# Attention's output projection in three passes of rounded parts, on one Trainium2 core

## Chip, core and metric

The kernel runs on one core of one Trainium2 chip (trn2). The metric is the device time of one execution in microseconds, lower is better. It is one fused kernel: eight sequences of 512 tokens pass through two attention layers, and then through a mixture of experts. Everything is float32 in and out.

## The reference, cut to what matters

`hidden` is (8, 512, 256), 4,096 tokens in all. Everything in attention is done per sequence (batch b); `_layernorm`, `rmsnorm`, `rope` and `qk_norm` are the usual ones.

```python
def sdpa(q, k, v, mask):
    scores = einsum('bhqd,bhkd->bhqk', q, k) / sqrt(HD)      # 16 heads of 16, 4 kv heads
    probs = softmax(where(mask, scores, -1e30))
    return einsum('bhqk,bhkd->bhqd', probs, v)

x = _layernorm(hidden)
x = x + merge_heads(sdpa(..., causal)) @ g_wo                # global layer, 256 x 256
x = x + merge_heads(sdpa(..., causal & window 64)) @ l_wo    # local layer, 256 x 256
x = hidden + _layernorm(x)
out = x + _layernorm(ffn(_layernorm(x)))                     # 8 experts, top 2, F = 1024
```

The change is in how the two products `@ g_wo` and `@ l_wo` are formed.

## The kernel before

**Stages.** Attention with the router runs to about 640 us, the experts to about 1290 us, a last stage with the final layer norm to the end. Each stage is a block in which every engine has a queue of its own, written out in order; engines meet only at semaphores, and the next stage starts when all are through.

**Items and halves.** Attention handles 16 items `ITEMS[k] = (layer, batch)`: k = 0 to 3 are global layers, then local and global alternate to k = 11, then k = 12 to 15 are local. The loop of every engine runs over halves k = -2 to 16, and within a half over steps s. A half of a global item has 20 steps (called wide here: `WIDE`), one of a local item 12 (`NARROW`, and `ENDING` for k from 13 on). In half k an engine works on several items at once: the scores and exponentials of item k, the rest of item k-1, the projections of item k+2, and the router's flow of an earlier batch (`tail_flow`). At which step something is done is written in the tables `WIDE`, `NARROW`, `ENDING`; all engines go by the same tables.

**Scores.** At even steps TensorE forms two score chunks (`score_chunk`, L625 and L632, a 128x1024 bank each, two banks). Chunk c waits for the exponential of chunk c-2. ScalarE takes one exponential per step (`exp_chunk`, L839) and then whatever the tables put at this step: the high parts of the next item's q and k (`split_parts`, L871), the copy of the turned x to xT (L899), values and squares (L884, L888), and the short logarithms and exponentials of the norms (L857, L859). `pv_unit` (L692) multiplies by V.

**From OP to OT.** When a group g of four heads is done, VectorE's `normalise` transposes it (L1047), forms the reciprocals (L1051), scales (L1055), and after every second group transposes again into OT (L1059). The second of these two transposes of item k-1 comes at step 0 of half k, behind TensorE's last `pv_unit` of that item.

**Projection.** `project_out(k-1, u)` (L713) waits for OT and forms two units u of four float32 products each, 128 columns of OT against WO (128x256). Each is recorded as two loads and two products. The units stand at steps 4 and 6 of a wide half, 9 and 10 of a narrow one, 2 and 4 of an ending one. VectorE adds the result to Hs (`residual`, L1065), which releases the PSUM bank. All small results of TensorE share three PSUM banks in one ring (`bank_table`), so a bank that VectorE releases late delays the next user.

**Restack.** The high and low parts of q and k (L871 on ScalarE, `low_part` L1037 on VectorE; q and k of item k+1, at the steps "split": 2, 3, 5 in a wide half, 1, 1, 2 in a narrow or ending one) are written by SyncE's queue to DRAM (L473, L476) and read back as KS and QS (L498, L502). The scores of the next half wait for these.

**Setup.** SyncE's queue loads WO in 16 pieces (L462). GpSimd sets VA and KS (L577 to L586) and then adds the two halves of the rotation (L594) for each item, the first in half -2.

## Time and profile before

| | us |
|---|---|
| median of 3 runs (1324.15 to 1332.99) | 1329.32 |
| profiled execution | 1336.67 |
| its span, first to last instruction | 1334.9 |
| busy TensorE products | 1147.7 |
| busy TensorE weight loads | 966.8 |
| busy VectorE | 862.4 |
| busy ScalarE | 602.9 |
| busy GpSimd | 244.0 |
| busy products, loads and VectorE, ScalarE from 100 to 500 us | 366.7, 238.9, 276.6, 272.2 |

The last row is the stretch of attention in which all eight sequences are under way. Products are pipelined, so a busy TensorE need not be at its peak. In rows of a timeline the first number is the start in us from the span's start, the second the time from the first start to the last end of the merged instructions (x says how many); a number in brackets is idle time of the engine before it and what ended it, where "issue" stands for nothing that the profile shows. PE is the TensorE product, PEld its weight load, DVE VectorE, ACT ScalarE, POOL GpSimd, SPq SyncE's queue. A row of busy time by stretch has: length, busy us and count of PE, PEld, DVE, ACT, POOL, then the granted clock, the share of the DMA engines and GB/s.

### The profile page before, as it was taken

To read this page: it belongs to the slowest core of one execution; us is meant where nothing else is said; L and a number is where in the kernel's file an instruction comes from. 1 tells how busy PE (TensorE), PEld (TensorE's weight loads), DVE (VectorE), ACT (ScalarE), POOL (GpSimd) and SP (SyncE) were. 2 spreads that over 40 slices of the span, in tenths; PEclk is the share of its full clock that TensorE was granted. 3 is DMA by queue.
4 is the path that set the end of the run, shared out by engine and by line. 5 is a ranking of instruction groups with operands and counts; after the bars stand their busy time and mean duration, and the time that the engine had idled before them with its cause. 6 is when DMAs were issued, how large, how long until landed. Compare 5 with 4: busy or idle time off the path is not lost. (4 is left out here: it accounts for less than half of the span.)

```text
span 1334.9 us, 30068 instructions
## 1 busy us (share of the span) xinstructions
PE 1147.7 (86%) x9450; PEld 966.8 (72%) x9451; DVE 862.4 (65%) x2462; ACT 602.9 (45%) x1195; POOL 244.0 (18%) x219
## 2 busy tenths in 40 slices
PE   3799999898989997773299999999999999999960
PEld 2455566565656565553299999999999999999950
DVE  4655566776767677554466766757586767667537
ACT  4467775766666665431222423323232424233225
POOL 4111111122121313223201111111111111111110
PEclk9799999998999998885599999999999999999985
DMA  3587668788786868836813324151424242241216
GB/s 105 142 200 181 157 161 188 174 192 202 170 211 160 217 154 210 228 115 241 279 40 85 71 39 127 32 127 29 116 33 102 55 99 61 32 127 33 34 19 250
DMA packets 106230, 173.35 MB, mean 130 GB/s; under 512 B 9968, under 2 KB 74224, under 8 KB 102000
## 3 DMA queue, kind: packets, MB, share of 16 engines
q1 hardware_dynamic: 91504, 149.73, 42.9%
q0 software_dynamic: 13440, 17.97, 8.1%
q10 hardware_dynamic: 1152, 4.19, 0.8%
q8 instruction: 44, 0.72, 0.2%
q14 instruction: 90, 0.74, 0.2%
HBM read 112.69 MB, written 59.16 MB: 129 GB/s over the span
## 5 line engine op out<-in xcount | busy, mean ns | idle before, releaser
L1369 PE MATMUL HB<-hx,hi 128*128 128x256 f32 x1152 | 326.4, 283 | 2.3 <-DVE lx L1488 2.3
L1369 PE MATMUL HB<-lx,hi 128*128 128x256 f32 x1152 | 322.6, 280 | 0.0
L1369 PE MATMUL HB<-hx,lo 128*128 128x256 f32 x1152 | 322.6, 280 | 0.0
L839 ACT ACTIVATE probs<-SC 128x1024 f32<-128x1024 f32 (+2 forms) x288 | 252.1, 904 | 145.9 <-PE SC L625 87.4
L1457 ACT ACTIVATE gate_s<-HB 128x256 f32<-128x256 f32 x288 | 107.9, 382 | 347.3 <-PE HB L1369 340.5
L1519 DVE TENSOR_TENSOR prod<-gate_s,HB 128x256 f32<-128x256 f32 x288 | 120.8, 420 | 155.9 <-ACT gate_s L1457 110.5
L1369 PEld LDWEIGHTS HB<-hx,hi 128*128 128x128 f32 x1152 | 219.2, 190 | 2.7 <-DVE lo L1474 2.7
L1369 PEld LDWEIGHTS HB<-lx,hi 128*128 128x128 f32 x1152 | 217.8, 189 | 0.0
L1369 PEld LDWEIGHTS HB<-hx,lo 128*128 128x128 f32 x1152 | 217.5, 189 | 0.0
L1331 POOL DMA_INDIRECT ys<-ysb,dest_u x72 | 113.5, 1577 | 535.2 <-ACT ysb L1441 508.5
L1379 PE MATMUL YB<-hi,hh 128*128 128x256 f32 x576 | 162.3, 282 | 3.6 <-DVE lh L1523 3.1
L1379 PE MATMUL YB<-hi,lh 128*128 128x256 f32 x576 | 160.1, 278 | 0.0
L1379 PE MATMUL YB<-lo,hh 128*128 128x256 f32 x576 | 159.9, 278 | 0.0
L625 PE MATMUL SC<-QS,KS 128*128 128x256 f32 x608 | 122.7, 320 | 33.4 <-ACT probs L839 17.3
L625 PEld LDWEIGHTS SC<-QS,KS 128*128 128x128 f32 x608 | 97.6, 202 | 63.0 <-issue 32.1
L692 PE MATMUL OP<-probs,VA 128*32 128x192 f32 (+4 forms) x2048 | 143.2, 400 | 0.0
L1523 DVE TENSOR_TENSOR lh<-prod,hh 128x256 fp32r<-128x256 f32 x288 | 122.6, 426 | 9.8
L594 POOL TENSOR_TENSOR R<-R,T 128x320 f32<-128x320 f32 x64 | 55.3, 864 | 370.6 <-DVE T L1019 370.6
L1047 DVE STREAM_TRANSPOSE turned<-OP 128x512 f32<-128x512 f32 x64 | 45.7, 714 | 107.7 <-PE OP L692 107.6
L1379 PEld LDWEIGHTS YB<-hi,hh 128*128 128x128 f32 x576 | 108.6, 189 | 6.6 <-DVE lh L1523 6.2
L1379 PEld LDWEIGHTS YB<-lo,hh 128*128 128x128 f32 x576 | 108.7, 189 | 0.0
L1379 PEld LDWEIGHTS YB<-hi,lh 128*128 128x128 f32 x576 | 108.1, 188 | 0.0
(157 smaller groups left out, 1633.4 us busy)
## 6 DMA issues: line engine op xcount, KB each, us to landing
QS<-q_stack SPq DMA_DIRECT2D x64, 512.0 KB, 10.4
KS<-k_stack SPq DMA_DIRECT2D x64, 384.0 KB, 8.5
raw<-in_w SPq DMA_DIRECT2D x96, 256.0 KB, 3.3
q_stack<-hl_q SPq DMA_DIRECT2D x64, 256.0 KB
xg<-xs SPq DMA_DIRECT2D x38, 260.0 KB, 3.0
k_stack<-hl_k SPq DMA_DIRECT2D x32, 256.0 KB
ys<-pads SPq DMA_DIRECT2D x1, 4352.0 KB, 15.6
Hs<-in_x SPq DMA_DIRECT2D x8, 512.0 KB, 9.0
```

What stands on the lines that cost most here:

```text
L594: nc.gpsimd.tensor_tensor(R[:, t, :], R[:, t, :], T2[:, t % 2, :], ALU.add).then_inc(rot_ready, 1)
L625: return mm(spread(out[:, at:at + 1], [[stride, HPG], [1, 64]]), KS[:, g, version, kt * P:(kt + 1) * P], spread(q, [[S, HPG], [1, 64]]), s ...
L692: last = mm(OP[32 * h:32 * h + 32, kt * P:kt * P + w], VA[k % VRING][:, kt, g, :], weights(k, g, kt, h), start=(kt == 0 and l == 0), stop= ...
L839: return nc.scalar.activation(spread(probs[:, 0, at:at + 1], dst), spread(SC[c % 2][:, 512 * bank:512 * bank + 1], src), ACT.Exp, scale=SCALE)
L1047: v.transpose(turned[:, :], OP[:, :]).then_inc(op_read, 1)
L1331: nc.gpsimd.indirect_dma_start(dram["ys"], bass.IndirectOffsetOnAxis(ap=dest_u[:, s, m:m + 1], axis=0), ys[:, s, m, :], None, compute_op=A ...
L1369: last = mm(out, w[:, a, c], x[:, s, a, :], start=(a == 0 and p == 0), stop=(a == DH - 1 and p == 2))
L1379: last = mm(YB[s][:, m, :], h[:, k, m * P:(m + 1) * P], w[:, f, :], start=(f == 0 and m == 0 and p == 0), stop=(f == FC - 1 and m == MT // ...
L1457: nc.scalar.activation(gate_s[:, k, :], HB[k][:, 0:MT], ACT.Silu).then_inc(silu_done, 1)
L1519: v.tensor_tensor(prod[:, k, :], gate_s[:, k, :], HB[k][:, MT:2 * MT], ALU.mult).then_inc(gated, 1)
L1523: v.tensor_tensor(lh[:, k, :], prod[:, k, :], hh[:, k, :].bitcast(F32), ALU.subtract).then_inc(h_lo, 1)
```

## The change

- WO and OT are split into a rounded high part and a low part, both of type float32r: WH, WO for the weights; OH, OT for the activations. One float32 product becomes three float32r ones: high x high, low x high, high x low. The low x low product is left out. A unit has 12 products in place of 4.
- The weights are split once, at the start, by GpSimd: two copies and two subtracts of 128x512, behind its setup of KS.
- In each half, ScalarE copies the whole of OR (128x1024, the item's output, what OT was) to OH. This stands at step 1, behind the exponential of this step, and waits for VectorE's second transpose and for the two units of the item before (OH is one buffer). VectorE subtracts OH from OR into OT at step 2, ahead of all else at this step. The projection waits for the latter.
- OR and OT, and WR and WO, lie at the same addresses. To make room, buffers of the tile table and of the setup now lie where others end their life; no instruction is added or taken away by that.

```diff
--- before.py
+++ after.py
@@ -227,13 +227,8 @@
     nt = sb("nt", [P, E])
     ends = sb("ends", [P, E])
     upto = sb("upto", [P, E, E])
...
+    past, of_past = A["past"], A["of_past"]
+    expert_f, first_f, row_f, fresh_f, live_f = (A["by_tile"][:, n, :] for n in range(5))
     round_f = sb("round_f", [P, 1])
     steps = Steps(dve, done, 99, 0)
 
@@ -307,17 +302,21 @@
         zeros_b = sb("zeros_b", [P, 32], BF16)
 
         W = [sb(f"W{l}", [P, DH, NPROJ]) for l in range(2)]
-        WO = [sb(f"WO{l}", [P, KVH // 2, D]) for l in range(2)]
+        with nc.sbuf_tensor("WR0", [P, KVH // 2, D], F32) as WR0, nc.sbuf_tensor("WR1", [P, KVH // 2, D], F32) as WR1:
+            WR = (WR0, WR1)
+        WO = [sb(f"WO{l}", [P, KVH // 2, D], F32R) for l in range(2)]
+        WH = [sb(f"WH{l}", [P, KVH // 2, D], F32R) for l in range(2)]
         gate = sb("gate", [P, DH, E])
         normw = sb("normw", [P, 2, DH])
-        down = sb("down", [P, DH, LAT])
-        up = sb("up", [LAT, 2 * KVH * HD])
-        downT = sb("downT", [LAT, DH, P])
 
         Hs = sb("Hs", [P, HRING, TT, D])
         xT = sb("xT", [P, DH, S])
         R = sb("R", [P, TT, NQK])
+        with nc.sbuf_tensor("past", [P, NT1, E], F32) as A["past"], nc.sbuf_tensor("by_tile", [P, 5, NT1], F32) as A["by_tile"]:
+            pass
         T2 = sb("T2", [P, 2, NQK])
+        with nc.sbuf_tensor("of_past", [P, NT1, E], F32) as A["of_past"]:
+            pass
         SQ = sb("SQ", [P, 2, NQK])
         SS = sb("SS", [P, TT, H + KVH])
         RL = sb("RL", [P, TT, H + KVH])
@@ -332,7 +331,10 @@
         turned = sb("turned", [P, S])
         both = sb("both", [P, S])
         inv = sb("inv", [P, S // 32])
-        OT = [sb(f"OT{n}", [P, KVH // 2, S]) for n in range(2)]
+        with nc.sbuf_tensor("OR0", [P, KVH // 2, S], F32) as OR0, nc.sbuf_tensor("OR1", [P, KVH // 2, S], F32) as OR1:
+            OR = (OR0, OR1)
+        OT = [sb(f"OT{n}", [P, KVH // 2, S], F32R) for n in range(2)]
+        OH = sb("OH", [P, KVH // 2, S], F32R)
         st = sb("st", [P, TT, 6])
         mv = sb("mv", [P, TT, 2])
         vv = sb("vv", [P, TT])
@@ -341,6 +343,9 @@
         rr1 = sb("rr1", [P, 2, TT])
 
         Xres = sb("Xres", [P, TT, D])
+        with nc.sbuf_tensor("down", [P, DH, LAT], F32) as down, nc.sbuf_tensor("up", [LAT, 2 * KVH * HD], F32) as up, \
+                nc.sbuf_tensor("downT", [LAT, DH, P], F32) as downT:
+            pass
         Ff = sb("Ff", [P, 2, TT, XW])
         bias2 = sb("bias2", [P, TT])
         FT = sb("FT", [P, DH, S])
@@ -392,6 +397,7 @@
         k_stacked = [sem(f"k_stacked{g}") for g in range(KVH)]
         q_stacked = [sem(f"q_stacked{g}") for g in range(KVH)]
         scored, exped, pv_done = sem("scored"), sem("exped"), sem("pv_done")
+        wo_split, ot_turned, ot_high = sem("wo_split"), sem("ot_turned"), sem("ot_high")
         op_read, sums_inv, scaled, ot_done = sem("op_read"), sem("sums_inv"), sem("scaled"), sem("ot_done")
         xres_in = sem("xres_in")
         var2_ready, ln2_done, rstd2_ready = sem("var2_ready"), sem("ln2_done"), sem("rstd2_ready")
@@ -431,6 +437,13 @@
 
         def bank(key):
             return PR[BANK[key][0]]
+
+        order = [(k, s) for k in HALVES for s in range(steps(k))]
+        turned_at = {(i, g): n for n, (k, s) in enumerate(order) for i, g, _ in after(k, s, (TT - 1,)) if g == KVH - 1}
+
+        def outputs(k, s, behind):
+
+            return [ig for ig, n in turned_at.items() if order[min(n + behind, len(order) - 1)] == (k, s)]
 
         @block.sync
         def _(sp):
@@ -459,7 +472,7 @@
                 for h in range(HPG):
                     for n in range(2):
                         row = 32 * h + HD * n
-                        sp.dma_start(WO[l][row:row + HD, :, :], v[h, n]).then_inc(wo_in, 16)
+                        sp.dma_start(WR[l][row:row + HD, :, :], v[h, n]).then_inc(wo_in, 16)
             load_x(1)
             load_x(2)
 
@@ -584,6 +597,13 @@
                 nc.gpsimd.tensor_copy(KS[row:row + 64, g, 1:, :].rearrange("p v (t k) -> p v t k", t=TT),
                                       spread(const[row:row + 64, at:at + 1], [[P, 4], [0, TT], [1, P]])
                                       ).then_inc(setup_g, 1)
+
+            pool.wait_ge(wo_in, 16 * 4 * HPG)
+            for l in two:
+                nc.gpsimd.tensor_copy(WH[l][:, :, :], WR[l][:, :, :]).then_inc(wo_split, 1)
+                pool.wait_ge(wo_split, 2 * l + 1)
+                nc.gpsimd.tensor_tensor(WO[l][:, :, :], WR[l][:, :, :], WH[l][:, :, :].bitcast(F32),
+                                        ALU.subtract).then_inc(wo_split, 1)
 
             def half(k):
                 at = places(k)
@@ -705,13 +725,14 @@
             def project_out(k, u):
                 l, key = ITEMS[k][0], ("wo", k, u)
                 if k == 0 and u == 0:
-                    pe.wait_ge(wo_in, 16 * 4 * HPG)
-                pe.wait_ge(ot_done, 2 * (k + 1))
+                    pe.wait_ge(wo_split, 4)
+                pe.wait_ge(ot_done, k + 1)
                 pr = open_bank(pe, key)
                 for j in range(2):
                     for m in range(KVH // 2):
-                        last = mm(pr[:, D * j:D * (j + 1)], OT[k % 2][:, m, (2 * u + j) * P:(2 * u + j + 1) * P],
-                                  WO[l][:, m, :], start=(m == 0), stop=(m == KVH // 2 - 1))
+                        for p, (o, w) in enumerate(((OH, WH), (OT[k % 2], WH), (OH, WO))):
+                            last = mm(pr[:, D * j:D * (j + 1)], o[:, m, (2 * u + j) * P:(2 * u + j + 1) * P],
+                                      w[l][:, m, :], start=(m == 0 and p == 0), stop=(m == KVH // 2 - 1 and p == 2))
                 done(last, key)
 
             def turn(k, f):
@@ -892,6 +913,12 @@
                 for s in range(steps(k)):
                     if 0 <= k < NK:
                         exp_chunk(k, s)
+                    for i, g in outputs(k, s, 1):
+                        for u in two:
+                            if i > 0:
+                                act.wait_ge(*filled(("wo", i - 1, u)))
+                        act.wait_ge(ot_turned, 2 * i + 2)
+                        nc.scalar.activation(OH[:, :, :], OR[i % 2][:, :, :], ACT.Copy).then_inc(ot_high, 1)
                     if k + 2 < NK and s == at["turned"]:
                         for f in range(DH if at is not WIDE else 1):
                             key = ("turn", k + 2, f)
@@ -1051,12 +1078,16 @@
                 v.reciprocal(inv[:, :], blocks[:, :, HD]).then_inc(sums_inv, 1)
                 dve.wait_ge(sums_inv, 4 * k + g + 1)
                 if g % 2 == 0 and not first:
-                    dve.wait_ge(ot_done, 2 * k + g // 2)
+                    dve.wait_ge(ot_turned, 2 * k + g // 2)
                 v.tensor_tensor(filled_, blocks[:, :, 0:HD], spread(inv[:, 0:1], [[1, S // 32], [0, HD]]),
                                 ALU.mult).then_inc(scaled, 1)
                 if g % 2:
                     dve.wait_ge(scaled, 4 * k + g + 1)
-                    v.transpose(OT[k % 2][:, g // 2, :], both[:, :]).then_inc(ot_done, 1)
+                    v.transpose(OR[k % 2][:, g // 2, :], both[:, :]).then_inc(ot_turned, 1)
+
+            def output_low(k, g):
+                dve.wait_ge(ot_high, k + 1)
+                v.tensor_tensor(OT[k % 2][:, :, :], OR[k % 2][:, :, :], OH[:, :, :].bitcast(F32), ALU.subtract).then_inc(ot_done, 1)
 
             def residual(k, u):
                 b, key = ITEMS[k][1], ("wo", k, u)
@@ -1151,6 +1182,8 @@
             def half(k):
                 at = places(k)
                 for s in range(steps(k)):
+                    for i, g in outputs(k, s, 2):
+                        output_low(i, g)
                     for i, g, _ in after(k, s, (TT - 1,)):
                         normalise(i, g)
                     if k + 2 < NK and s == at["turned"]:
```

## Rows read from the trace of the kernel before

**Rows 1.** The page, 40 slices of 33.4 us: granted TensorE clock, tenths of full speed

```profile
PEclk9799999998999998885599999999999999999985
```

**Rows 2.** Waits of 0 to 560 us: us in total, times, longest us

```profile
ACT probs L839 <- PE SC L625: 74.1, 48, 5.4
ACT probs L839 <- PE SC L632: 54.4, 37, 3.1
PE SC L625 <- ACT probs L839: 11.7, 10, 3.2
```

**Rows 3.** Timeline of projection units (start us, us, work), and a stretch of the experts

```profile
131.49 1.89 PE L713 MATMUL PR<-WO,OT 128*128 128x256 f32 x8
...
604.75 3.76 PE L713 MATMUL PR<-WO,OT 128*128 128x256 f32 x8
...
700.00:760.00 60.00, 59.56 (x511) 59.15 (x510) 39.64 (x105) 21.51 (x52) 11.61 (x8) 1.00 0.34 82
```

**Rows 4.** Groups by form (busy us, mean ns) and L1080's tile (ns min/median/max)

```profile
L1418 ACT ACTIVATE hi<-raw 128x512 fp32r<-128x512 f32 x96 | 53.4, 621 | 57.4 <-PE YB L1379 57.4
...
L1080 DVE TENSOR_TENSOR Xres<-Xres,Ff x8: 1225/1713/1722, 245.2 to 618.6; 128x1024 f32<-128x1024 f32 x8
```

**Rows 5.** Timeline, start of half 2, a wide one

```profile
122.73 2.85 ACT L839 ACTIVATE probs<-SC 128x1024 f32<-128x1024 f32 x3
...
127.01 1.03 ACT L839 ACTIVATE probs<-SC 128x1024 f32<-128x1024 f32 x1 [1.43 <-PE SC L632]
...
127.59 0.71 DVE L1059 STREAM_TRANSPOSE OT<-both 128x512 f32<-128x512 f32 x1
...
128.41 1.01 ACT L839 ACTIVATE probs<-SC 128x1024 f32<-128x1024 f32 x1
...
129.54 0.30 PEld L625 LDWEIGHTS SC<-QS,KS 128*128 128x128 f32 x2 [0.25 <-issue]
```

**Rows 6.** Timeline, the same place in the first and last of seven wide halves

```profile
92.44 0.71 DVE L1059 STREAM_TRANSPOSE OT<-both 128x512 f32<-128x512 f32 x1
92.51 1.02 ACT L839 ACTIVATE probs<-SC 128x1024 f32<-128x1024 f32 x1 [2.61 <-PE SC L632]
...
428.22 1.02 ACT L839 ACTIVATE probs<-SC 128x1024 f32<-128x1024 f32 x1 [1.41 <-PE SC L632]
428.36 0.71 DVE L1059 STREAM_TRANSPOSE OT<-both 128x512 f32<-128x512 f32 x1
```

**Rows 7.** Timeline, VectorE at the start of the narrow halves 4 and 6

```profile
195.72 0.71 DVE L1059 STREAM_TRANSPOSE OT<-both 128x512 f32<-128x512 f32 x1
...
196.36 0.64 DVE L1037 TENSOR_TENSOR hl_k<-PR,hl_k 64x512 fp32r<-64x512 f32 x1
...
262.18 0.71 DVE L1059 STREAM_TRANSPOSE OT<-both 128x512 f32<-128x512 f32 x1
...
264.81 0.67 DVE L1037 TENSOR_TENSOR hl_k<-PR,hl_k 64x512 fp32r<-64x512 f32 x1
```

**Rows 8.** TensorE's first product of half 5, QS loads, and busy time behind it

```profile
QS<-q_stack SPq DMA_DIRECT2D x64, 512.0 KB, 10.4
...
216.83 0.48 PE L625 MATMUL SC<-QS,KS 128*128 128x256 f32 x2 [1.78 <-issue]
...
218.00:222.00 4.00, 4.00 (x44) 2.70 (x44) 1.25 (x3) 1.52 (x2) 0.00 (x0) 0.57 1.07 216
```

**Rows 9.** Timeline, transpose and projection in the ending halves 13 and 16

```profile
496.71 0.71 DVE L1059 STREAM_TRANSPOSE OT<-both 128x512 f32<-128x512 f32 x1
...
499.33 1.97 PE L713 MATMUL PR<-WO,OT 128*128 128x256 f32 x8
...
599.22 1.99 PE L713 MATMUL PR<-WO,OT 128*128 128x256 f32 x8 [1.02 <-DVE OT L1059]
```

**Rows 10.** Timeline of GpSimd, last setup instruction and first of the steady work

```profile
16.86 1.88 POOL L584 CAST KS<-const 64x2048 fp32r<-64x2048 f32 x1
27.21 0.85 POOL L594 TENSOR_TENSOR R<-R,T 128x320 f32<-128x320 f32 x1 [8.46 <-DVE T L1019]
```

More of the change, by code:

```diff
@@ L229, in tile_table @@
     upto = sb("upto", [P, E, E])
-    past = sb("past", [P, NT1, E])
-    of_past = sb("of_past", [P, NT1, E])
-    expert_f = sb("expert_f", [P, NT1])
-    first_f = sb("first_f", [P, NT1])
-    row_f = sb("row_f", [P, NT1])
-    fresh_f = sb("fresh_f", [P, NT1])
-    live_f = sb("live_f", [P, NT1])
+    past, of_past = A["past"], A["of_past"]
+    expert_f, first_f, row_f, fresh_f, live_f = (A["by_tile"][:, n, :] for n in range(5))
     round_f = sb("round_f", [P, 1])
```

## The prediction

> **What bounds the kernel now.** I read the page first. The clock row of the 40 slices [rows 1] shows full or nearly full clock up to slice 15 (about 500 us), a low stretch to about 665 us (the end of attention and the change of stage), full clock through the experts. The change touches only the first part, attention, which ends near 640 us. The experts start from attention's last scatter, so whatever attention gains or loses moves the end one for one.
>
> Within attention the pace is set by a loop between TensorE and ScalarE: a pair of score chunks needs the exponentials of the pair before. The waits of the first 560 us say so from both sides [rows 2]: ScalarE's exponentials wait for scores (74.1 and 54.4 us), and score products wait for exponentials (11.7 us in ten pieces at L625 alone). So the products come a little before the exponentials in the mean, and TensorE is the nearer bound, but at some steps of a half it is ScalarE that is late. Queues are worked through in order, so a wait in ScalarE's queue holds the exponentials behind it. That is the place to look at, for the change puts one into each half.
>
> **TensorE's part.** A unit of `project_out` is 4 float32 products, each two records: 8 records of 256 columns. From the first start to the last end they take 1.89 us, the last one 0.38, so the pitch is (1.89 - 0.38)/7 = 0.216 us and a unit 1.73 us [rows 3]. The new unit is 12 products of the kind that the experts run back to back: 511 in 60 us, pitch 0.117 us [rows 3], so 1.41 us. Saved per unit: 0.32 us at full clock. At half clock passes take twice as long (the last unit takes 3.76 us for its 8 records [rows 3]), so about 0.65 us is saved. Over 32 units, three of them slow, this is 29 x 0.32 + 3 x 0.65 = 11 us. By the Trainium skill (FP8 and Floating Point Precision, TensorE Precision Notes) a true float32 product is four passes through the array, and by its page TensorE: Matmul & The Clock Gate (Back-to-back issue gap) a 256-column pass is 256/2.4 + 2.5 = 109 ns; by that estimate a new unit would be 1.31 us and 32 units would save 3 us more than by the row. The sum goes by the row.
>
> **The two new steps.** ScalarE forms the high part: 128x1024 from SBUF. The nearest rows are the 128x512 copy of the experts, 0.62 us mean, and the 128x1024 exponential, 1.02 us [rows 4, 5]; bounds 0.95 and 1.2 (twice the half-size row), and I take 1.0, since the large form pays the fixed part once. VectorE forms the low part, 128x1024 with two SBUF inputs: the add of that very shape takes 1.22 to 1.71 us [rows 4]; I take 1.25, near the low end, since VectorE's other forms are steady, and 1.7 as the other end. The Trainium skill (GPSIMD Engine Reference, Key points) has a VectorE instruction with two SBUF inputs contend with GpSimd for SBUF; by it the low part would take the longer time wherever GpSimd works beside it, and as far as the spread of these eight adds goes the trace agrees; at 1.7 the four ending halves would be 1.8 us longer. Over 16 items that is 16 us on ScalarE and 20 us on VectorE, neither of which is full. What counts is where they stand. ScalarE takes the high part at step 1 of a half, behind exponential 1 and **behind the wait for the second transpose of OT**, ahead of this step's splits and of exponential 2.
>
> **Wide halves (k = 1, 2, 3, 5, 7, 9, 11).** Take k = 2 [rows 5]. Exponential 1 ends at 125.58. The transpose that ScalarE will wait for starts at 127.59 and lasts 0.71. Today exponential 2 has started by then, at 127.01. In its new place it starts at 127.59 + 0.71 + 1.0 = 129.30: 2.3 us later. The high-part split and exponential 3 follow it directly, so they shift as much. Has TensorE slack? Score chunk 5 needs exponential 3, which ends at 128.41 + 1.01 = 129.42, and the chunk starts at 129.54 after a short wait: none. So TensorE loses the whole shift there. The first of the seven halves (k = 1) has transpose 92.44 and exponential 92.51, the last (k = 11) 428.36 and 428.22 [rows 6]; the same reading over all seven gives transpose minus exponential from -0.07 to +0.58, sum 1.5. Lost: 7 x 1.71 + 1.5 = 13.5 us. Given back by 14 faster units: 4.5. Net +9.0. If the copy costs 0.95 or 1.2, this is +8.6 or +10.4. VectorE's low part comes behind it but is ready before TensorE asks at steps 4 and 6, so it costs nothing there (if the cover went, it would cost its 1.25).
>
> **Narrow halves.** Here the splits of q and k, too, stand behind the wait. For k = 4 the transpose starts at 195.72, so the copy ends near 197.43 and the split of k near 198.0; its low part starts today at 196.36 [rows 7], so the restack to DRAM and the next half are +1.7. For k = 6 (and 8, 10, 12 alike) VectorE is held up by the router's work: the k split would be there at 262.18 + 0.71 + 1.0 + 0.6 = 264.5, the low part starts at 264.81 today anyway [rows 7]: +0.1 at most. Does the faster projection help here? It comes at the end of the half, and the next half opens with a wait of TensorE of 1.78 us that is no engine's [rows 8]: the reload of QS and KS, issued behind the restack. So the gain of these units only lengthens that wait. Narrow halves: +1.7 + 4 x 0.1 = +2.1.
>
> **Ending halves (13 to 16).** Here the projection stands at step 2, the step of the low part, so both new operations lie bare in front of it. k = 13: transpose 496.71, copy to 498.4, two splits to 499.5, exponential 2 to 500.4, the last split and the low part around 502.1, projection at 502.2 in place of 499.33 [rows 9]: +2.9, less 0.65 for two units: +2.2. k = 14 by the same reading +0.7, k = 15 +0.4 (its second unit runs at half clock and gives 0.65 back). k = 16: TensorE starts the moment OT is there, at 599.22 [rows 9], now 1.0 + 1.25 us later; less 0.32 and 0.65: +1.3. Sum +4.6.
>
> **Setup.** GpSimd splits WO: two casts and two subtracts. Its queue is empty from 16.86 + 1.88 = 18.7 to 27.21 [rows 10]; by its own rates there (64x2048 cast 1.88, 128x320 add 0.85) a cast is 0.5 and a subtract 1.4, together 3.8 us. Hidden, with 4.7 us to spare; all four exposed at most if the weights came after 23 us. Renamed buffers and moved table tiles run nothing new.
>
> **The clock.** TensorE's idle stretches grow where it already idles most. After the 1.78 us wait the granted clock is 0.57 for 4 us [rows 8], which costs 4 x 0.43 = 1.7 us. The new stalls (1.6 and 0.9 us close together in k = 2 and 3, less elsewhere) may bring from none to six more such stretches, 0 to 10 us; I take one: +1.7.
>
> **Sum.** 9.0 + 2.1 + 4.6 + 1.7 = +17.4, call it 17 us: the profiled execution's 1336.7 us would become 1353.6. The median of the runs shown is 1329.3, 0.6% below it, so I predict 1346.
>
> **Rivals.** A: the work is hidden. ScalarE is busy only two thirds of attention, and if its wait falls where exponentials have slack, only the faster products are left: -11 at full effect, -8 with the share of the narrow halves lost to the reload: 1318 to 1321. It decides once exponential 3 may come 2.3 us later without a product waiting. Against it stands that chunk 5 starts 0.1 us behind exponential 3 [rows 5]. B: partial absorption. TensorE catches up later in a wide half (its waits for xT, the splits), half of the 13.5 goes: +6 to +10 without clock loss, 1331 to 1340. C: the clock falls in most of the wide halves and in the ending ones (4 to 6 stretches): +22 to +26, 1351 to 1356. In its favour: the clock fell right behind a gap of this size there [rows 8]; against it, that in k = 2 the stall is in two pieces with work between. D: the low part takes 1.7 us and delays the splits behind it, so the restack of all narrow halves and the ending projections come 0.5 us later: 4 x 0.5 + 1.8 = +4, 1350, inside the forecast's spread.
>
> **Chances.** Forecast 0.45, C 0.2, B 0.25, A 0.1. About 1% (13 us) is what a measurement of this kernel can tell from no change. The forecast lies 17 us out with some 5 of uncertainty, so 0.35 of its 0.45 is over 1%; with C 0.55 slower. Same: the rest of the forecast, B and a little of A, 0.38. Faster: 0.07. The range leaves out most of A and the far end of C: 1331 to 1358.
>
> **What would show it.** Right: in k = 2 exponential 2 starts about 1.7 us after the start of OT's second transpose, score chunks 4 and 5 wait for ScalarE in each wide half, the wait of score products for exponentials at L625 rises from 11.7 us by 10 or more, units of `project_out` are at 1.4 us, the experts' stage is as long as before. Wrong: the high-part copy starts late or takes 1.5 us, chunk 5 no later than before relative to its half, or the stage of the experts changed. More low digits in the clock row before 500 us speak for C.

## The result and the profile after

| | before | after |
|---|---|---|
| median, us (4 runs each, same chip) | 1329.99 (1324.15 to 1332.99) | 1365.55 (1364.64 to 1372.61) |
| ratio, 95% interval | | 1.0274 (1.0242 to 1.0306) |
| profiled execution, span | 1334.9 | 1364.6 |
| granted clock, mean | 0.936 | 0.929 |
| end of attention (last write of the slot table, `pad_i`) | 634.8 | 666.0 |
| experts, first to last product | 660.1 to 1288.5 | 689.6 to 1318.7 |

The kernel is slower by 35.6 us in the median (2.7%), by 29.7 us in the two profiled executions. The forecast was +17 us, with an upper end of 1358. So the direction is right and the size is missed by half. The rest of this document works with the profiled +31.2 us at the end of attention; most of the other 6 us of the median is that the profiled execution of before (1336.67) lay 6.7 us above 1329.99, and that of after 0.9 us above its median.

The page of the kernel after, its totals, clock row and exponentials (line L860 is L839 of before):

```profile
PE 1148.9 (84%) x9578; PEld 971.1 (71%) x9579; DVE 884.2 (65%) x2478; ACT 616.0 (45%) x1211; POOL 250.0 (18%) x223
...
PEclk9799999999999999786589999999999999999985
...
L860 ACT ACTIVATE probs<-SC 128x1024 f32<-128x1024 f32 (+2 forms) x288 | 251.6, 902 | 116.3 <-PE SC L645 70.2
```

Against [rows 1] the clock row shows the low digits of the ending halves and little else: what happened ahead of 500 us is too fine for slices of 34 us. The experts last about as long as before (629.1 us against 628.4). All of the loss lies in attention.

The waits of 0 to 600 us of the kernel after (us in total, times, longest us), which answer to [rows 2]:

```profile
ACT probs L860 <- PE SC L645: 62.6, 42, 5.3
ACT probs L860 <- PE SC L652: 45.7, 30, 4.7
ACT OH L921 <- DVE OR L1086: 44.2, 15, 5.0
...
PE SC L645 <- ACT probs L860: 19.7, 17, 3.5
...
PE SC L652 <- ACT probs L860: 13.9, 17, 1.4
```

ScalarE now stands 44.2 us in front of its new copy, 2.9 us per item. Its waits for scores fell by 20.2 us (128.5 to 108.3), and TensorE's waits for exponentials at L645 rose from 11.7 to 19.7. Up to 590 us, the place that 560 had before, both waits of TensorE for exponentials are already as large; the one at L652 was 7.3 us before (L632) and is 13.9. This is what a loop of two engines looks like when the second one gets work and a wait put in.

Groups by form, 0 to 600 us, kernel after:

```profile
L734 PE MATMUL PR<-WH,OH 128*128 128x256 f32 x116 | 35.7, 308 | 3.1 <-DVE OT L1090 2.0 <-DVE hl_q L1064 1.1
...
L1090 DVE TENSOR_TENSOR OT<-OR,OH 128x1024 fp32r<-128x1024 f32 x15 | 18.1, 1204 | 1.2 <-ACT OH L921 1.2
...
L921 ACT ACTIVATE OH<-OR 128x1024 fp32r<-128x1024 f32 x15 | 15.9, 1057 | 44.2 <-DVE OR L1086 44.2
```

The copy takes 1.06 us (taken: 1.0), the low part 1.20 (taken: 1.25), steadily: over all 16 items 1.19 to 1.23.

The timeline of half 2 in the kernel after, the place of [rows 5] (start us, us, work, idle before and its releaser):

```profile
131.30 0.71 DVE L1086 STREAM_TRANSPOSE OR<-both 128x512 f32<-128x512 f32 x1
...
132.13 1.06 ACT L921 ACTIVATE OH<-OR 128x1024 fp32r<-128x1024 f32 x1 [2.83 <-DVE OR L1086]
133.09 1.01 ACT L860 ACTIVATE probs<-SC 128x1024 f32<-128x1024 f32 x1
...
134.02 1.22 DVE L1090 TENSOR_TENSOR OT<-OR,OH 128x1024 fp32r<-128x1024 f32 x1
...
134.15 0.50 PE L652 MATMUL SC<-QS,KS 128*128 128x512 f32 x1 [1.41 <-ACT probs L860]
...
134.47 1.00 ACT L860 ACTIVATE probs<-SC 128x1024 f32<-128x1024 f32 x1
...
135.62 0.64 PE L645 MATMUL SC<-QS,KS 128*128 128x256 f32 x2 [0.74 <-ACT probs L860]
```

Exponential 2 starts 133.09 - 131.30 = 1.79 us after the transpose, where 1.71 was forecast. TensorE then stands 1.41 and 0.74 us for chunks 4 and 5. The mechanism is there as described.

What was not described stands right behind it. Windows of the kernel after, then of the kernel before at the same places (us, then PE, PEld, DVE, ACT, POOL busy with instructions, granted clock, DMA share, GB/s):

```profile
132.40:135.80 3.40, 1.25 (x8) 0.80 (x6) 3.30 (x11) 3.40 (x5) 0.00 (x0) 0.99 0.58 122
135.80:139.20 3.40, 3.40 (x17) 1.73 (x17) 0.72 (x2) 2.38 (x5) 0.00 (x0) 0.50 0.17 40
```

```profile
128.70:132.10 3.40, 3.33 (x25) 2.18 (x23) 2.79 (x11) 2.84 (x6) 0.00 (x0) 1.00 0.73 149
...
132.10:135.50 3.40, 3.40 (x29) 2.51 (x29) 1.55 (x3) 2.80 (x4) 0.00 (x0) 1.00 0.29 78
```

The two waits and the score products between them leave TensorE busy for 1.25 of 3.40 us. Then the granted clock is 0.50 (the 1.2 GHz level) for 3.4 us, in which 17 products run where before ran 29. In half 3 the same comes at 173.3 us, in half 9 at 381.5.

Not every slow stretch lies behind this gap. The kernel of before has a wait of TensorE ahead of each wide half from 5 on that no engine ends; the forecast takes it for the reload of q and k, and it is called the reload wait here. The starts of half 7, before and after, and the stretch behind it in the kernel after:

```profile
285.13 0.48 PE L625 MATMUL SC<-QS,KS 128*128 128x256 f32 x2 [1.60 <-issue]
```

```profile
229.94 0.47 PE L645 MATMUL SC<-QS,KS 128*128 128x256 f32 x2 [3.04 <-issue]
...
301.46 0.48 PE L645 MATMUL SC<-QS,KS 128*128 128x256 f32 x2 [2.07 <-issue]
...
303.00:306.40 3.40, 3.40 (x51) 2.21 (x43) 1.06 (x3) 1.15 (x2) 0.00 (x0) 0.50 1.03 208
```

The first row of the kernel after is the start of half 5. These waits ahead of halves 5, 7, 9 and 11 were 1.78, 1.60, 1.70 and 1.71 us and are 3.04, 2.07, 2.17 and 2.23. Before, a slow stretch followed one of the four, after it follows three.

The length of each half (first exponential to first exponential of the next), after minus before, with the stretches at half clock that begin in it (before / after; one that begins at the end of a half runs on into the next). Half 16 is counted from the end of the last exponential, its half clock to the end of attention:

| stretch | change, us | half clock, us |
|---|---|---|
| up to the first exponential (56.2, 58.4) | +2.2 | |
| half 0 | +0.6 | 0 / 0 |
| wide 1, 2, 3 | +0.9, +3.3, +3.3 | 3.4, 0, 0 / 3.4, 3.4, 3.4 |
| wide 5, 7, 9, 11 | +3.0, +2.0, +4.1, +3.2 | 3.4, 6.8, 3.4, 3.4 / 6.8, 6.8, 6.8, 6.8 |
| narrow 4, 6, 8, 10, 12 | +2.9, +0.3, -0.6, -0.8, -0.3 | 0 / 0 |
| ending 13, 14, 15, 16 | +2.6, +0.8, -0.3, +4.2 | 61.6 / 73.0 |
| sum | +31.2 | |

### The profile page after: what moved, and what is told of

It reads as the page before. It is cut to its first block and busy times, and to the rows that moved or that the text cites. A ratio compares the mean times of both kernels' runs of the same rounds, so it can differ in the third digit from the quotient of the medians.

```text
span 1364.6 us, 30375 instructions
## 1 busy us (share of the span) xinstructions
PE 1148.9 (84%) x9578; PEld 971.1 (71%) x9579; DVE 884.2 (65%) x2478; ACT 616.0 (45%) x1211; POOL 250.0 (18%) x223
## 5 line engine op out<-in xcount | busy, mean ns | idle before, releaser
L860 ACT ACTIVATE probs<-SC 128x1024 f32<-128x1024 f32 (+2 forms) x288 | 251.6, 902 | 116.3 <-PE SC L645 70.2
L645 PE MATMUL SC<-QS,KS 128*128 128x256 f32 x608 | 124.4, 324 | 43.2 <-ACT probs L860 22.7
L645 PEld LDWEIGHTS SC<-QS,KS 128*128 128x128 f32 x608 | 99.5, 207 | 73.2 <-issue 42.2
L712 PE MATMUL OP<-probs,VA 128*32 128x192 f32 (+4 forms) x2048 | 148.1, 411 | 0.0
```

The lines of the kernel that those rows point to most:

```text
L645: return mm(spread(out[:, at:at + 1], [[stride, HPG], [1, 64]]), KS[:, g, version, kt * P:(kt + 1) * P], spread(q, [[S, HPG], [1, 64]]), s ...
L712: last = mm(OP[32 * h:32 * h + 32, kt * P:kt * P + w], VA[k % VRING][:, kt, g, :], weights(k, g, kt, h), start=(kt == 0 and l == 0), stop= ...
L860: return nc.scalar.activation(spread(probs[:, 0, at:at + 1], dst), spread(SC[c % 2][:, 512 * bank:512 * bank + 1], src), ACT.Exp, scale=SCALE)
```

## The experiments

Four reasons compete for the 31 us: the copy's wait in ScalarE's queue (the forecast), the fallen clock behind it (rival C), the low part and its length (rival D), and the setup, which the forecast took as free. The runs take them one by one.

**The wait alone.** The kernel before, with only this in ScalarE's loop of steps:

```diff
                         exp_chunk(k, s)
+                    if s == 1 and 0 <= k - 1 < NK:
+                        act.wait_ge(ot_done, 2 * k)
```

> The kernel before with one thing added: at step 1 of each half ScalarE waits for OT's second transpose, no copy, no low part, float32 products. Theory (the order, not the work, is the larger part): exponential 2 of the wide halves starts 0.8 us after the start of the transpose plus nothing, so 0.8 to 1.4 us later than before; 7 x 0.8 + 1.5 = 7 us in the wide halves, 1 us in half 4, 2 us in the ending ones, and one to four more slow-clock stretches: +10 to +15, total 1340 to 1345. Rival (the copies' own time does it, the wait is hidden by work of the same length): within 3 us of the kernel before.

Median 1342.35 (1337.44 to 1343.81) against 1331.55, ratio 1.0074 (1.0054 to 1.0095): +11 us for no work at all, as far as the medians tell. The profiled execution was the fastest of the seven, and in it attention ends only 1.6 us later than before: its halves 1 to 12 hold three slow stretches where before has six, and its ending halves are 3.2 us shorter. Timeline of this kernel, half 2:

```profile
127.64 0.71 DVE L1061 STREAM_TRANSPOSE OT<-both 128x512 f32<-128x512 f32 x1
128.39 1.02 ACT L839 ACTIVATE probs<-SC 128x1024 f32<-128x1024 f32 x1 [2.75 <-DVE OT L1061]
...
129.46 0.50 PE L632 MATMUL SC<-QS,KS 128*128 128x512 f32 x1 [0.39 <-ACT probs L839]
...
130.94 0.47 PE L625 MATMUL SC<-QS,KS 128*128 128x256 f32 x2 [0.74 <-ACT probs L839]
```

Exponential 2 is 1.3 us later, counted from the group of exponentials in front of it (128.39 - 122.78 in place of 127.01 - 122.73), and halves 2 and 3 are 1.32 and 1.34 us longer. So in these halves the shift is passed on one for one: rival A (hidden) falls for them. The clock did not fall in either half; the stalls are 0.39 and 0.74 us.

**Only the order changed.** The same operations, with the copy in step 3 (wide) or 6 (narrow) in place of 1, and the low part one step behind the copy (4 or 7). In the ending halves nothing is moved.

```diff
-                    for i, g in outputs(k, s, 1):
+                    for i, g in outputs(k, s, HIGH[0 if places(k) is WIDE else 1 if places(k) is NARROW else 2]):
```

> All of the change stays; only the places of the two new steps move: ScalarE's high part from step 1 to step 3 of a wide half and step 6 of a narrow one, VectorE's low part from step 2 to step 4 and step 7 (ending halves as in the changed kernel). Theory (ScalarE's wait for OT's second transpose ahead of exponential 2, and the slow-clock stretches that the stall brings): by then the transpose is long done, so exponential 2 comes as in the kernel before, the seven wide halves lose their +19.7 us and come out 2 us shorter than before, narrow ones about 0; what stays is +2.8 at the start and +7 in the ending halves: attention ends near 643 us in place of 666, total about 1342 us. Rival (three passes with their extra weight loads, or the low part on VectorE, cost by themselves wherever they stand): 1358 us or more, wide halves still 2 us longer than before each.

Median 1362.69 (1357.94 to 1365.72), ratio 1.0231 (1.0191 to 1.0271): an end near 1342 was expected, and only some 3 us are back in the median. In the profile halves 2 and 3 are at +0.7 each in place of +3.3, with no stretch at half clock; attention ends at 657.1, 8.8 us earlier than in the kernel after. But the copy had only moved the bill. Waits of 0 to 600 us, and the timeline of half 2, of this kernel:

```profile
PE PR L737 <- DVE OT L1093: 17.4, 12, 3.0
...
PE SC L648 <- ACT probs L863: 14.7, 11, 3.5
```

```profile
133.37 0.39 PE L737 MATMUL PR<-WH,OH 128*128 128x256 f32 x1 [1.13 <-DVE OT L1093]
```

Now the projection, at step 4, waits for the low part: 17.4 us in twelve waits. The clock fell less often than in the kernel after: seven slow stretches begin in halves 1 to 12, for 11 there and six before. Three of them begin in half 7, which costs +5.0.

**Filling the gap.** To separate the wait from the clock, 32 small bf16 products of zeros, which add nothing to OP, are issued in front of chunks 4 and 5 of each wide half but half 0.

```diff
+                        keep = places(k) is WIDE and k > 0 and s == 4
+                        for c, n in ((s, 5), (s + 1, 3)):
+                            for _ in range(n if keep else 0):
+                                for h in range(HPG):
+                                    mm(OP[32 * h:32 * h + 32, :], zeros_b[:, :], spread(ones_b[:, 0:1], [[0, S]]), ...)
```

> The changed kernel with work for TensorE in its new stalls: at step 4 of the wide halves 1 to 11, ahead of score chunks 4 and 5, 20 and 12 products of zeros by ones (512 columns, four side by side, adding zero to the open sum in OP), about 1.2 and 0.7 us at full clock. It parts the clock from the wait. Theory (about a third of the 30 us is granted clock that falls behind the stall): the stall is filled and not made longer, the five extra slow stretches of the wide halves (3.4 us each, worth 1.7 us) are gone, the wide halves gain 8 us in the mean, total 1357 us. Rival (the clock falls for the idle time later in a half, or there are as many slow stretches by chance): nothing is gained, 1365 us or, by work that lengthens the stalls, up to 5 us more.

Timeline and windows of this kernel, half 2; then the window of half 2 of the kernel after:

```profile
130.72 1.27 PE L805 MATMUL OP<-ones_b,zeros_b 128*32 128x512 bf16 x20
...
132.20 0.50 PE L652 MATMUL SC<-QS,KS 128*128 128x512 f32 x1 [0.21 <-ACT probs L865]
...
132.87 0.84 PE L805 MATMUL OP<-ones_b,zeros_b 128*32 128x512 bf16 x12
```

```profile
125.40:161.50 36.10, 34.34 (x276) 20.18 (x276) 20.97 (x48) 25.50 (x39) 3.48 (x4) 1.00 0.74 169
...
130.50:133.90 3.40, 3.19 (x40) 1.46 (x39) 3.28 (x11) 3.40 (x5) 0.00 (x0) 1.00 0.82 167
```

```profile
127.30:165.00 37.70, 33.98 (x244) 20.30 (x244) 20.98 (x48) 25.60 (x38) 3.48 (x4) 0.95 0.68 161
```

The window of the filled gap shows TensorE busy for 3.19 of 3.40 us. With TensorE kept busy over the same wait the clock stays at 1.00 and the half takes 36.1 us in place of 37.7. Halves 2 and 3 are +1.65 and +1.74, where the forecast's own sum for half 2 (a shift of 1.71 + 0.58, less two units at 0.32) is +1.65. So in these halves the wait costs 1.7 us and the fallen clock 1.6 us on top. The whole kernel got no faster (1364.47, ratio 1.0233, 1.0179 to 1.0287): in this profile no slow stretch lies behind the filled gaps, but one lies behind the reload wait ahead of each of halves 5, 7, 9 and 11 (2.99, 2.07, 2.06 and 2.09 us), ten begin in halves 1 to 12 for 11 in the kernel after, and half 13 has 20.5 us at half clock in place of 10.2. The seven wide halves cost +15.0 in place of +19.7. So the filling shows what the clock costs in halves 2 and 3, and not that it can be kept up over the whole of attention.

**No low part.** The products read the high part twice, the subtraction is left out.

```diff
-                for p, (o, w) in enumerate(((OH, WH), (OT[k % 2], WH), (OH, WO))):
+                for p, (o, w) in enumerate(((OH, WH), (OH, WH), (OH, WO))):
```

> The changed kernel without VectorE's low part (all three passes read the high part, so the low part's product is left out); TensorE waits for ScalarE's copy alone. Theory (in the wide halves VectorE's step is covered, in the ending ones its 1.2 us lie bare in each): wide halves within 0.3 us of the changed kernel, ending halves 3 to 4 us shorter in sum: about 1361 us. Rival (VectorE's added 19 us and not ScalarE's wait delay the banks and the restack): wide and narrow halves fall by 1 us or more each, total below 1350 us.

Median 1361.04, ratio 1.0215 (1.0179 to 1.025): attention ends 4.9 us earlier (661.1). That is not the worth of the 16 subtractions, 19 us of VectorE: eight slow stretches begin in halves 1 to 12 in place of 11, and three at 1.6 us are an estimate of 4.8. The ending halves cost +6.3 in place of +7.3, where 3 to 4 us less were expected, with more half clock in them (78.7 us for 73.0). Windows of this kernel, half 2 whole, and its gap:

```profile
127.80:163.90 36.10, 32.41 (x244) 19.53 (x244) 19.90 (x47) 25.44 (x38) 3.48 (x4) 1.00 0.68 162
...
132.90:136.30 3.40, 1.24 (x8) 0.79 (x7) 2.25 (x10) 3.40 (x5) 0.00 (x0) 1.00 0.31 68
```

This is the useful accident of the study. The gap is the same as in the kernel after (1.24 of 3.40 us busy), the clock happened not to fall in half 2, and the half is +1.69. In half 3 of the same run it fell, for 3.4 us, and the half is +3.33. With the filled gap that makes two kernels in which such a half without the fall costs 1.7. With the fall there are nine that cost 3.2 to 3.3: this half 3, and halves 2 and 3 of the kernel after and of the three below that leave them alone (late split, plain ending, filled half 16). It also says that such a gap invites a fall and does not force it.

**The setup.** GpSimd's split of WO is made to wait for VectorE's setup.

```diff
             pool.wait_ge(wo_in, 16 * 4 * HPG)
+            pool.wait_ge(setup_v, 2)
```

> The changed kernel, but GpSimd splits the output weights only after VectorE has scaled the projection weights. Theory (in the setup VectorE's tensor_scalar from SBUF runs slower while GpSimd copies and subtracts): VectorE's four normalising instructions take 3.4 us again in place of 4.8, the first exponential comes 2 us earlier (56.4 in place of 58.4 us), total about 2 us less, 1363 us. Rival (the 2 us are the half clock at the start, which fell otherwise): the first exponential stays at 58 us.

Setup in the kernel after, GpSimd and VectorE, then the same of this kernel:

```profile
15.98 4.76 DVE L1007 TENSOR_SCALAR Hs<-Hs,mv,rr 128x256 f32<-128x256 f32 x4
...
18.58 0.67 POOL L603 CAST WH<-WR 128x512 fp32r<-128x512 f32 x1
19.34 1.25 POOL L605 TENSOR_TENSOR WO<-WR,WH 128x512 fp32r<-128x512 f32 x1
...
21.68 1.09 DVE L1027 TENSOR_SCALAR W<-W,normw 128x256 f32<-128x256 f32 x1
```

```profile
16.09 3.45 DVE L1008 TENSOR_SCALAR Hs<-Hs,mv,rr 128x256 f32<-128x256 f32 x4
...
20.05 0.34 DVE L1028 TENSOR_SCALAR W<-W,normw 128x256 f32<-128x256 f32 x1
...
21.44 0.61 POOL L604 CAST WH<-WR 128x512 fp32r<-128x512 f32 x1 [2.70 <-DVE W L1031]
```

With GpSimd's split beside them the four tensor_scalar operations take 4.76 us, without it 3.45, and the scaling of W 1.09 in place of 0.34. The first exponential comes at 55.9 us in place of 58.4, and attention ends 2.0 us earlier. The medians (1366.11, ratio 1.0254, 1.022 to 1.0288) can't show 2 us. In all thirteen profiles, of both kernels and the eleven variants, the first exponential comes at 57.5 us or later where GpSimd splits during VectorE's setup, and at 56.6 or earlier where it doesn't. The Trainium skill (SBUF — State Buffer, "SBUF: two separate sides") says that GpSimd and a VectorE operation in a two-port mode take turns at a shared port pair, each holding it for a whole instruction. The rows agree as far as they go: the split slowed tensor_scalar, and single ones, not all alike. That these operations ran in such a mode no row shows.

**The ending halves as before.** High and low parts and the three passes are left out for the last four items, which take plain float32 products of the high weights.

```diff
+                        if k >= 12:
+                            last = mm(pr[...], OR[k % 2][...], WH[l][:, m, :].bitcast(F32), ...)
+                            continue
```

> The changed kernel, but the last four items (projected in the ending halves 13 to 16) use plain float32 products of OR and the high part of the weights, and neither ScalarE nor VectorE forms parts of them (the low part of the weights is left out there). Theory (in the ending halves both steps lie bare in front of the projection): the ending halves lose their +7.3 us, attention ends 7 us earlier, total 1358 us. Rival (they are longer because the stages before shifted them against DMAs and clock): less than 3 us gained.

Halves 13 to 16 are within 0.1 us of before, the others as in the kernel after. Attention ends at 660.4, 5.6 us earlier; median 1362.65, ratio 1.023 (1.0181 to 1.028). The price of the ending halves is real and local. Part of it in half 16 is seen in TensorE's timeline, of the kernel before behind the unit of [rows 9], then of the kernel after:

```profile
602.64 2.25 PE L757 MATMUL PR<-gate,FT 128*128 128x8 f32 x16 [1.43 <-issue]
```

```profile
628.68 0.58 PE L734 MATMUL PR<-WH,OH 128*128 128x256 f32 x1 [3.45 <-DVE OT L1090]
629.06 0.41 PE L734 MATMUL PR<-WH,OT 128*128 128x256 f32 x1
...
631.19 0.41 PE L734 MATMUL PR<-WO,OH 128*128 128x256 f32 x1
633.03 3.55 PE L778 MATMUL PR<-gate,FT 128*128 128x8 f32 x16 [1.43 <-issue]
```

The twelve products stand about 0.21 us apart, which is half clock: the unit takes 2.9 us where the eight records of before took 1.99. The gate's products follow at 3.55 us where they took 2.25 before.

**The clock in half 16.** Here 48 bf16 products of zeros run in front of the wait.

```diff
+                if k == NK - 1 and u == 0:
+                    for _ in range(12):
+                        for h in range(HPG):
+                            mm(pr[32 * h:32 * h + 32, :], zeros_b[:, :], spread(ones_b[:, 0:1], [[0, S]]), ...)
+                pe.wait_ge(ot_done, k + 1)
```

> The changed kernel, with 48 products of zeros by ones (about 2.8 us) into the free bank of the last projection, ahead of its wait in half 16. Theory (half 16 grew by 4.2 us, of which 2.4 are the two bare steps and the rest is that TensorE idles 3.45 us there, so that the projection and the gate products behind it run at half clock): the first unit takes 1.4 us again in place of 2.9, half 16 is 1.5 to 2.5 us shorter, total 1363 us. Rival (the clock was low there for other reasons): half 16 unchanged.

TensorE's timeline of this kernel:

```profile
630.57 2.80 PE L733 MATMUL PR<-ones_b,zeros_b 128*32 128x512 bf16 x48
634.09 0.39 PE L739 MATMUL PR<-WH,OH 128*128 128x256 f32 x1 [0.73 <-DVE OT L1095]
...
635.51 0.28 PE L739 MATMUL PR<-WO,OH 128*128 128x256 f32 x1
637.22 1.92 PE L783 MATMUL PR<-gate,FT 128*128 128x8 f32 x16 [1.42 <-issue]
```

The unit is at full clock, the gate at 1.92 us, and half 16 costs +0.7 in place of +4.2: 3.5 us of it were clock. The median doesn't show it (1369.22, ratio 1.0286, 1.0252 to 1.032): in the profile halves 13 and 14, which the edit leaves alone, had 20.5 and 17.1 us at half clock in place of 10.2 and 13.7, and cost +5.2 and +4.4.

**What the products give back, from both sides.** Once the kernel after with plain float32 products of the high parts (VectorE's low part is formed and not read), once the new products with little of the work for them (the kernel after without a low part, and with a copy in halves 1 and 2 only; the later products read old high parts).

```diff
-                        for p, (o, w) in enumerate(((OH, WH), (OT[k % 2], WH), (OH, WO))):
-                            last = mm(pr[...], o[...], w[l][:, m, :], ...)
+                        last = mm(pr[...], OH[...].bitcast(F32), WH[l][:, m, :].bitcast(F32), ...)
```

> The changed kernel with plain float32 products again, of the high parts alone (the low parts are formed but enter no product, so part of the computation is left out). It measures what the three passes give back. Theory (the products save 0.32 us a unit at full clock, and all of it counts except in the narrow halves): 6 to 9 us slower than the changed kernel, about 1373 us. Rival (TensorE is not the bound there and the cheaper products give nothing): the same as the changed kernel, 1365 us. Rival (three passes cost more than four): faster than 1365 us.

```diff
+                    for i, g in outputs(k, s, 1) if k <= 2 else ():
+                        act.wait_ge(ot_turned, 2 * i + 2)
+                        nc.scalar.activation(OH[:, :, :], OR[i % 2][:, :, :], ACT.Copy).then_inc(ot_high, 1)
```

> The products of the change alone: three float32r passes a product, weights split at the start, but the high part is formed for the first two items only and no low part at all (all later products use the stale high part, so the result of the projection is left out); TensorE waits for OT's transpose as in the kernel before. Theory (the products give back 0.32 us a unit, 0.65 at half clock, less in the narrow halves; the setup costs 2.3 us): 8 - 2.3 = 6 us faster than the kernel before, 1325 us. Rival (three passes are no cheaper in place): 1332 us or slower.

With float32 products 1372.51 (1369.34 to 1378.95), ratio 1.0289 (1.0253 to 1.0325). That is 6.4 us above the median of the kernel with the late split of WO, run on the same chip, some 2 us of it the setup, and 7.0 above the kernel after; the intervals overlap. With the new products and little work for them, 1335.05, ratio 1.0027 (1.0 to 1.0054). Its halves 3 to 12 are 3.4 us shorter than before in sum, where the forecast's arithmetic says 5 wide halves x 2 x 0.32 = 3.2 and nothing from the narrow ones. The ending halves are 5.2 us shorter, but that isn't all saving: they were 3.2 us shorter in the kernel with the wait alone, which has float32 products. Its first three halves, two of them with a copy, cost +7.3, and the setup +1.4; that ate it up. So the best case of this change, its saving without its costs, looks like a handful of microseconds.

**Mended versions.** First, the split in two parts of 128x512, each where its half of the heads is done, with the split of WO late; then the same, with the four last items left on float32 products (WO put together again by GpSimd in half 11).

```diff
-        def outputs(k, s, behind):
-            return [ig for ig, n in turned_at.items() if order[min(n + behind, len(order) - 1)] == (k, s)]
+        def outputs(k, s, late):
+            out = []
+            if 0 <= k - 1 < NK and s == ((2, 3), (6, 7), (1, 2))[kind(k)][late]:
+                out.append((k - 1, 1))
+            if 0 <= k < NK and s == ((13, 14), (11, 11), (8, 9))[kind(k)][late]:
+                out.append((k, 0))
+            return out
```

> All of the change, placed by what the runs so far show: each item's parts are formed in two pieces of 128x512; the piece of the first transpose is done half a half earlier, in the shade (steps 13 and 14 of a wide half, 11 of a narrow, 8 and 9 of an ending one), the piece of the second at steps 2 and 3 of a wide half, 6 and 7 of a narrow one, 1 and 2 of an ending one; the weights are split after VectorE's scaling. Theory (only what stands between the second transpose and the next exponentials or the projection costs): wide halves 0 to -0.5 us each, no new slow stretches, ending halves +3 in place of +7, start 0: total 1327 to 1335 us, level with the kernel before. Rival (the added work on ScalarE and VectorE costs wherever it stands, as the late placement left +0.7 us in each wide half): 1340 to 1350 us.

> The placement in two pieces (parts of the first transpose in the shade, parts of the second at steps 2 and 3 or 6 and 7, weights split after VectorE's scaling) for items 0 to 11; items 12 to 15 keep plain float32 products, without high and low parts, and the float32 weights of the local layer are put together again from their parts by one GpSimd addition after half 11. Nothing is left out. Theory (with the steps out of the way before exponential 2 and no projection lying bare, only the cheaper products are left, less some slow stretches by chance): wide halves +1 in sum, narrow -1, ending 0, start -1: 1328 to 1336 us, level with the kernel before or up to 0.5% faster. Rival (the added work on ScalarE and VectorE costs even in the shade): 1340 us.

In two parts: 1343.79 (1339.63 to 1347.9), ratio 1.0081 (1.0053 to 1.0109). The seven wide halves cost +1.0 in sum in place of +19.7, the narrow ones -0.8 in place of +1.4, the ending ones still +7.7. With the ending ones on float32: 1338.83 (1333.53 to 1343.56) against 1334.0, ratio 1.004 (1.0018 to 1.0062). This is the best version with the three passes, and it is still not faster than before. Timeline of the mixed version, half 2:

```profile
126.10 0.71 DVE L1106 STREAM_TRANSPOSE OR<-both 128x512 f32<-128x512 f32 x1
...
126.85 0.63 ACT L941 ACTIVATE OH<-OR 128x512 fp32r<-128x512 f32 x1 [0.29 <-DVE OR L1106]
...
127.87 1.00 ACT L880 ACTIVATE probs<-SC 128x1024 f32<-128x1024 f32 x1
```

The copy takes 0.63 us, waits 0.29 and stands behind exponential 2 instead of ahead of it; halves 2 and 3 are +0.3 each. What is left lies mostly in halves 5, 7, 9 and 11 (+6.8). The same halves cost +1.9 in the version in two parts, which places the parts of items 0 to 11 alike. The two profiles differ in the clock: ten slow stretches begin in halves 1 to 12 of the mixed version, five in those of the other. Three of the ten lie behind the reload waits of 1.95 to 2.05 us ahead of halves 7, 9 and 11. So most of the +6.8 goes with the clock, which differs by that much between profiles of like code.

## Why the prediction came out as it did

**Right: where the cost arises.** The chain "copy waits for the transpose, exponential 2 behind it, chunks 4 and 5 behind that" is in the trace step by step (1.79 us for 1.71, copy 1.06 for 1.0, low part 1.20 for 1.25). The wait alone costs +1.3 us in halves 2 and 3, and half 2 without a fall of the clock cost 1.65 to 1.69 for the 1.65 of the working. Rival A fell with this, rival B (half of it absorbed) for these halves too, and rival D, for the low part never took 1.7 us. That 1.65 was hit is partly luck: exponential 2 comes 2.37 us later by the traces (2.29 taken), the two units save 0.38 (0.64 taken), and some 0.3 of the remaining 2.0 is caught up later in the half. Of the signs named, the wait at L625 rose by 8.0 us and not by 10 or more, a unit takes 1.5 us and not 1.4, and low digits before 500 us, the sign for rival C, do not show although C held.

**Right by luck: "narrow +2.1".** It measured +1.4, with k = 4 at +2.9 for 1.7 and the other four at -1.4 for +0.4. By the time within the halves, the narrow ones of before hold 6.7 us at half clock (ends of stretches that begin in the wide ones), those of after 2.1. At 1.6 us for 3.4 that is an estimate of 2.2 us given back, so without the clock they cost some 3.6. In half 4 the reload wait behind it grew by 1.26 us (1.78 to 3.04).

**Wrong: the clock term, +1.7 for "one such stretch".** The wide halves cost +19.7 us, and +9.0 was forecast. Five more stretches of 3.4 us at half clock begin in them, in halves 2, 3, 5, 9 and 11. At the 1.6 us measured in halves 2 and 3 that is 8 us, where 1.7 was taken. Only those of halves 2, 3 and 9 lie behind the copy's gap. Half 11 has its own behind the reload wait, half 5 at its end, behind a wait of 1.22 us for the router's FT, and half 7 traded one at its end for one behind the reload wait. In the kernel after and the three that run the same code in these halves, every one of halves 5, 7, 9 and 11 has a stretch behind the reload wait (seven times) or behind the copy's gap (ten times, once both), where before had one in four. Which of the two it is changes between profiles of the same code. The forecast named this as rival C, priced each stretch rightly (1.7), and gave it 0.2 because "in k = 2 the stall is in two pieces with work between". The windows of half 2 show that the pieces did not help: TensorE was busy for 1.25 of 3.40 us and the clock fell. The row for that was in the forecast [rows 8]: one wait of 1.78 us, then 0.57. The new waits of half 2 add up to 2.15 us. The Trainium skill (TensorE: Matmul & The Clock Gate, "HAM oscillation — how this bites in real kernels") tells of a loop with waits of about 3 to 5 us for a transfer: the clock falls in each, and the next products start slowly. Here the clock fell behind shorter waits, of 1.41 and 0.74 us, and behind the same waits it once did not, in half 2 without the low part.

**Wrong: half 16 in "ending +4.6".** The ending halves measured +7.3. Halves 13, 14 and 15 came to +3.1 for a forecast of 3.3. Half 16 cost +4.2 for 1.3. The step that failed is the saving taken off there, "less 0.32 and 0.65": it prices the first unit at full clock, as in [rows 9]. Behind the longer wait (3.45 us in place of 1.02) the unit and the gate ran at half clock: +0.9 in place of -0.32 for the unit, +1.3 for the gate. With the gap filled half 16 costs +0.7.

**Wrong: "Setup. Hidden, with 4.7 us to spare".** The cover was looked for in GpSimd's queue alone, and that queue was indeed empty. But the work slowed VectorE's tensor_scalar operations beside it, and those lie on the path: +2.2 us at the first exponential.

**Mis-sized: the saving of a unit, 0.32.** In the run with the filled half 16 the twelve products of a unit start between 634.09 and 635.51, 1.42 us, and with 0.12 for the last a unit is 1.54 us for the 1.41 forecast: the second product starts 0.24 us behind the first, not 0.12. Saved are 0.19 us at full clock, so some 7 us over the kernel in place of 11. The traces of half 1 agree: from a unit's first product to the next product behind the unit it is 1.54 and 1.83 us before, 1.51 and 1.51 after. The run with float32 products gives 4.4 (6.4 less the 2 of the setup) to 7.0, with overlapping intervals.

**The sum.** Forecast 9.0 + 2.1 + 4.6 + 1.7 = 17.4, measured 19.7 + 1.4 + 7.3 + 2.8 (setup and half 0) = 31.2. Of the 13.8 us between them 9.0 lie in the wide halves, 2.7 in the ending ones, 2.8 in setup and half 0, and -0.7 in the narrow ones. By the time within the halves the wide ones have 35.5 us at half clock for 13.8 before. The 21.7 more, at 1.6 us for 3.4, are an estimate of 10.2 us where 1.7 was taken: 8.5 of the 9.0. What stays open is the choice of the halves in which the clock falls. Kernels with the same code in halves 1 to 12 had 10, 11, 11 and 13 slow stretches in them, and there is one profile of each, so a stretch or two either way is in every sum here.

## What to carry to other kernels

A wait put into the queue of an engine in a two-engine loop can cost its whole length (it did in halves 2 and 3), and then the gap can cost again through TensorE's clock: price each new gap at the gap plus the slow stretch that follows comparable gaps in the trace, add up waits that stand close together, and take "no fall" only where a row shows it. For an operation that is to be hidden, look at what the engines beside it do at that time, not at its own queue alone. And ask what the saving is worth at best (here some 7 us of 1330, against 16 copies and 16 subtractions) before the order of the costs is looked at.

## What the runs showed of the hardware that was not expected

- GpSimd's cast and subtract of 128x512 tiles stretch VectorE's 128x256 tensor_scalar, one at a time, from 0.34 to 1.09 us, while the 128x1024 subtraction of two SBUF tiles in the steady halves stays at 1.19 to 1.23 us.
- A gap in which TensorE is busy 1.25 of 3.40 us was followed by 3.4 us at clock 0.50 in nine of ten such halves (halves 2 and 3 of five profiles), and once, with 1.24 of 3.40, by none. Each stretch cost 1.6 us there.
- A stretch like it followed the reload wait of TensorE in one of four wide halves of before (waits of 1.60 to 1.78 us) and in three of four of after (2.07 to 3.04 us). Whether the longer wait is the reason no run shows.
- Filling one gap with products of zeros keeps the clock there (34.34 of 36.10 us busy at 1.00), and the time as a whole stayed where it was.
